# The expert's bias: from two matmuls per tile on TensorE to an addition on VectorE

### Which function is being tuned?

```python
p = softmax(maximum(h @ gate_W + gate_b, EPS))
_, topk_idx = top_k(p, 2)
w = maximum(p, 0.1); w = w / w_of_the_two_chosen.sum()
comb = where(topk_mask, w, 0)
y = einsum('bsd,edf->bsef', h, expert_W) + expert_b
x = x + gb * einsum('bsef,bse->bsf', y, comb) / 2
```

### What was edited?

The two matmuls that add the expert's bias at the end of each tile are gone, with the table `eone` and the small `ball8`. A table `brep` holds all eight biases in each of the 128 partitions, 16 KB per partition in bf16. One DMA on GpSimd's queue fills it from the f32 biases in DRAM, ahead of the first gather, because its place belongs to the attention part until that has ended. VectorE loads the expert's number into a register, adds the bias from PSUM into `ysb`, and scales `ysb` in a second instruction. PSUM is free after the first. To make room, `hg` goes from eight buffers to six, `ysb` from six to four, and gathers run four tiles ahead in place of five.

```diff
-NHG = 8
-NYS = 6
-AHEAD = 5
+NHG = 6
+NYS = 4
+AHEAD = 4
...
+    brep = at("brep", [128, NEXP, 2 * HID], U8, RE)
...
-            if i == 0: ...
-                t.wait_ge(d_bex, 16)
-                t.wait_ge(v_y, i - 1)
+                t.wait_ge(v_y, 2 * (i - 1) - 1)
...
-                t.matmul(halves(y)[h], hgT[i % 3][:, k, :], pieces[w][0],
-                         start=(k == 0), stop=False)
+                m = t.matmul(halves(y)[h], hgT[i % 3][:, k, :], pieces[w][0],
+                             start=(k == 0), stop=(k == NCHUNK - 1))
...
-            for h in range(2):
-                m = t.matmul(halves(y)[h], eone[n][0:NEXP, j:j + 1].to_broadcast([NEXP, 128]),
-                             halves(ball8)[h], start=False, stop=True)
             m.then_inc(t_y, 1)
...
+            if i == 0:
+                v.wait_ge(d_bex, 16)
+            v.reg_load(bias_of, eoff[n][0:1, j:j + 1])
+            ev = v.snap(bias_of, min_val=0, max_val=NEXP - 1)
+            bias = brep[:, bass.ds(ev, 1), :][:, 0, :].bitcast(BF16)
+            v.tensor_tensor(ysb[i % NYS], psAB[i % 2], bias, ALU.add).then_inc(v_y, 1)
+            v.wait_ge(v_y, 2 * i + 1)
-            v.scalar_tensor_tensor(ysb[i % NYS], psAB[i % 2], wsl[n][:, j:j + 1],
+            v.scalar_tensor_tensor(ysb[i % NYS], ysb[i % NYS], wsl[n][:, j:j + 1],
                                    gb2[n], ALU.mult, ALU.mult).then_inc(v_y, 1)
...
-        g.wait_ge(t_o, NU)
-        g.dma_start(ball8, dball).then_inc(d_bex, 16)
+        g.wait_ge(t_T2, NU)
+        g.wait_ge(v_x1, X1 * NU)
+        for k in range(2):
+            g.wait_ge(d_x1w[k], 16 * NT)
+            g.wait_ge(d_h2w[k], 16 * NT)
+        g.dma_start(brep.rearrange("p e f -> p (e f)").bitcast(BF16),
+                    dball.rearrange("(o e) f -> o (e f)", o=1)
+                    .to_broadcast([128, NEXP * HID])).then_inc(d_bex, 16)
         for i in range(AHEAD):
             gather(i)
```

More of the change, by code:

```diff
@@ L51 @@
 MID = 8
-RT_D, RT_M, RT_WT, RT_POS, RT_E, RT_OH, RT = 4, 10, 31, 37, 42, 42, 77
+RT_D, RT_M, RT_WT, RT_POS, RT_E, RT_OH, RT = 4, 10, 31, 37, 41, 41, 76
 ROW_AT = {8: 2, 13: 3, 19: 4, 22: 5}
@@ L131, in build_program @@
     gb2 = [at(f"gb2{n}", [128, HID], BF16, SC + 22528 + 2048 * n) for n in range(N_SEQ)]
-    ball8 = at("ball8", [NEXP, HID], BF16, SC + 26624)
-    ysb = [at("ysb0", [128, HID], F32, SC + 28672)]
+    ysb = [at("ysb0", [128, HID], F32, SC + 28672), at("ysb1", [128, HID], F32, SC + 12288)]
     WO_AT = SC + 2 * W16
@@ L142, in build_program @@
     h2T = at("h2T", [128, NCHUNK, 128], BF16, RE + 16384)
-    ysb += [at(f"ysb{i}", [128, HID], F32, RE + 4096 * (i - 1)) for i in range(1, NYS)]
+    ysb += [at(f"ysb{i}", [128, HID], F32, RE + 16384 + 4096 * (i - 2)) for i in range(2, NYS)]
+    brep = at("brep", [128, NEXP, 2 * HID], U8, RE)
     esb = at("esb", [128, 128], F32, RE + 8192)
@@ L183, in build_program @@
     eoff = [place_at(f"eoff{n}", [128, NJ], I32) for n in range(N_SEQ)]
-    eone = [place_at(f"eone{n}", [128, NJ], BF16) for n in range(N_SEQ)]
     assert START + top <= 229344, top
@@ L861, in place @@
             v.wait_ge(v_rt, b + 40)
-            v.tensor_scalar(eone[n], r.E, cc(C_P, 1), None, ALU.is_equal).then_inc(v_rt, 1)
             v.tensor_scalar(eoff[n], r.E, 0.0, None, ALU.add).then_inc(v_rt, 1)
@@ L892, in finish @@
             v.tensor_scalar(r.E, tab[:, 0:NJ], 0.0, None, ALU.is_equal).then_inc(v_rt, 1)
-            v.wait_ge(v_rt, b + 75)
+            v.wait_ge(v_rt, b + RT_OH + 33)
             v.scalar_tensor_tensor(idx[n], r.E, cc(C_P, 1), tab[:, 0:NJ],
@@ L905, in combine @@
                 v.wait_ge(d_y[ORDER[i - NYS][0]], 16 * NTH[i - NYS])
[L906 to L911, removed]
-                v.wait_ge(t_g, NU)
-            v.scalar_tensor_tensor(ysb[i % NYS], psAB[i % 2], wsl[n][:, j:j + 1],
+            elif i == 2:
+                v.wait_ge(t_g, NU)
+            if i == 0:
[3 more added lines that the diff above has]
+            bias = brep[:, bass.ds(ev, 1), :][:, 0, :].bitcast(BF16)
+            place = bass.RegisterHandle(v.lower_ap(bias).regref, v.engine)
+            v.tensor_tensor(ysb[i % NYS], psAB[i % 2], bias, ALU.add).then_inc(v_y, 1)
+            for reg in (place, v.get_value_cache().lookup(bias.offset.val.left).val, ev.val):
+                v.free_register(reg)
+            v.wait_ge(v_y, 2 * i + 1)
+            v.scalar_tensor_tensor(ysb[i % NYS], ysb[i % NYS], wsl[n][:, j:j + 1],
                                    gb2[n], ALU.mult, ALU.mult).then_inc(v_y, 1)
+        bias_of = v.alloc_register("bias_of")
         v.memset(onesb, 1.0).then_inc(v_one, 1)
@@ L1081, in scatter @@
             n, j = ORDER[i]
-            g.wait_ge(v_y, i + 1)
+            g.wait_ge(v_y, 2 * (i + 1))
             if i == 0:
```

### Where does the old version spend its time?

The page is one execution under the profiler, slowest core; times in us unless marked ns, Lnnn a source line. Parts: engine busy times, 40 slices in busy tenths (PEclk is TensorE's granted clock), DMA queues, the critical chain, the costliest instruction groups (busy, mean ns, idle before and its releaser), DMA issues.

```text
span 1178.2 us, 16775 instructions; the slowest of 8 cores (1171.4 to 1178.2 us)
## 1 busy us (share of the span) xinstructions
PE 973.3 (83%) x5558; PEld 460.5 (39%) x5558; DVE 547.5 (46%) x801; ACT 313.7 (27%) x420; POOL 228.5 (19%) x200
## 2 busy tenths in 40 slices
PE   3359999999999985699954586299789989989994
PEld 0025544545554532244421343145334434444441
DVE  0166565465621244588668988554123223222221
ACT  2013433343336622244321111211112212222220
POOL 3100000000000010000000000223356455555552
PEclk9989999999999997899977788599999999999997
DMA  9999254554313089855596444845598889888897
GB/s 213 247 218 204 78 92 103 111 109 102 86 20 53 1 152 202 173 179 173 152 190 147 134 154 160 179 81 102 112 163 166 158 142 180 165 160 162 166 172 115
DMA packets 59614, 167.19 MB, mean 142 GB/s; under 512 B 8064, under 2 KB 8064, under 8 KB 59536
## 3 DMA queue, kind: packets, MB, share of 16 engines
q0 software_dynamic: 35888, 95.03, 47.8%
q1 hardware_dynamic: 23648, 71.10, 19.8%
HBM read 132.11 MB, written 67.65 MB: 170 GB/s over the span
## 4 chain that ended last, share of the span: by engine, by line
DMA 38%; PE 38%; DVE 10%; issue 8%; SPq 2%; ACT 1%; POOL 1%; DVEq 0%; POOLq 0%; ACTq 0%
DMA out<-ysb,idx 25%; PE psA L358 9%; PE psB L358 9%; DMA xo<-x 6%; DMA WM<-wmod 4%; PE psC L418 3%; PE psA L418 2%; DVE xo L724 2%; PE psB L418 2%; PE psA L531 2%; DVE ffst L727 2%; DMA hg<-h2scr,idx 2%; PE psB L436 2%; DVE t L721 1%; PE psA L436 1%
## 5 line engine op out<-in xcount | busy, mean ns | idle before, releaser
L1089 POOL DMA_INDIRECT out<-ysb,idx x78 | 124.0, 1590 | 193.2 <-DMA out<-ysb,idx 155.2
L531 PE MATMUL psA<-EXP,hgT 128*128 x624 | 148.4, 393 | 1.9 <-ACT hgT L1049 1.6
L531 PE MATMUL psB<-EXP,hgT 128*128 x624 | 141.0, 379 | 0.6
L913 DVE SCALAR_TENSOR_TENSOR ysb<-psA,wsl,gb 128x1024 f32<-128x1024 f32 x39 | 50.1, 1283 | 155.3 <-PE psA L536 124.3
L358 PE MATMUL psA<-WK,H1T 128*128 128x512 bf16 x512 | 117.3, 383 | 0.0
L358 PE MATMUL psB<-WQ,H1T 128*128 128x512 bf16 x512 | 115.7, 379 | 0.0
L913 DVE SCALAR_TENSOR_TENSOR ysb<-psB,wsl,gb 128x1024 f32<-128x1024 f32 x39 | 50.1, 1284 | 129.1 <-PE psB L536 111.8
L1063 POOL DMA_DIRECT2D EXP<-expw x8 | 7.0, 886 | 445.5 <-PE psC L418 168.8
L531 PEld LDWEIGHTS psA<-EXP,hgT 128*128 128x128 bf16 x624 | 61.7, 101 | 72.3 <-issue 12.1
L531 PEld LDWEIGHTS psB<-EXP,hgT 128*128 128x128 bf16 x624 | 59.6, 98 | 65.9 <-issue 1.8
L1076 POOL DMA_INDIRECT hg<-h2scr,idx x78 | 77.3, 990 | 38.2 <-issue 19.4
(11 more groups left out here) (166 smaller groups left out, 1202.4 us busy)
## 6 DMA issues: line engine op xcount, KB each, us to landing
xb<-x SPq DMA_DIRECT2D x32, 512.0 KB, 6.1
xo<-x SPq DMA_DIRECT2D x32, 512.0 KB, 5.3
EXP<-expw POOLq DMA_DIRECT2D x8, 2048.0 KB, 38.4
out<-xo SPq DMA_DIRECT2D x32, 512.0 KB, 3.6
WM<-wmod SPq DMA_DIRECT2D x16, 512.0 KB, 28.2
WMB<-wmod POOLq DMA_DIRECT2D x4, 2048.0 KB, 21.1
h2scr<-h2b SPq DMA_DIRECT2D x32, 256.0 KB, 5.6
WK<-wk POOLq DMA_DIRECT2D x8, 256.0 KB, 20.4
```

Source lines behind the costliest of these rows:

```text
L531: t.matmul(halves(y)[h], hgT[i % 3][:, k, :], pieces[w][0], start=(k == 0), stop=False)
L913: v.scalar_tensor_tensor(ysb[i % NYS], psAB[i % 2], wsl[n][:, j:j + 1], gb2[n], ALU.mult, ALU.mult).then_inc(v_y, 1)
L1089: g.indirect_dma_start(dout[n], bass.IndirectOffsetOnAxis(idx[n][:, j:j + 1], 0), ysb[i % NYS], None, compute_op=ALU.add).then_inc(d_y[n], 16)
```

### What were the times without the change?

| | |
|---|---|
| median of 3 runs | 1182.57 us (1181.72 to 1184.0) |
| profiled execution, time | 1179.77 us |
| its span, slowest core (core 3) | 1178.2 us |
| PE busy | 973.3 us (83%) |
| DVE busy | 547.5 us (46%) |
| POOL busy | 228.5 us (19%) |
| DMA share, GB/s in 900 to 1000 us | 0.87, 163 |
| PE busy in 900 to 1000 us | 95.47 us |

### What did the forecast say?

It took two close limits: TensorE's 4.54 us per tile and, on the chain of waits, the serial additions to the output. Sum: 1182.6 + 16 - 4 + 2, about 1196 us, range 1184 to 1208.

### Faster or slower?

The kernel now needs 3.1% more time.

The changed kernel takes 1220.08 us (median of 4 runs, 1215.77 to 1221.54), the kernel before 1182.8 us beside it. The ratio is 1.031 (95% interval 1.028 to 1.034), 37.3 us more. The predicted 1196 us had the direction and less than half of the size. Executions in which half of the chip ran at a lower clock, near 1280 us, are left out of the medians and ratios.

A forecast was written before the change was run, and what follows sets the result against it.

The forecast's parts named there:

- 16 us for the table's DMA: Start of the stage: the 2048 KB load ahead of the first gather makes the first addition 12 to 20 us later.
- 4 us back from TensorE: Roughly ten tiles near the middle, where the matmuls are on the path: 3 to 5 us back.
- 2 us for VectorE's second operation and the smaller sizes: Delayed results, with shorter buffers and gathers four ahead, matter only where a result is late: 2 us for both.
- TensorE's saving lies beside the path: All 78 tiles: about 0.55 us less each, 43 us off TensorE, nearly all beside the chain of waits.
- the serial chain: Additions to the output, each starting when its sequence's previous one has landed (7.69 us apart), carry the late start to the end.

### Why was the prediction wrong?

The measured 1220.08 us lie above the range of 1184 to 1208 us around the forecast of 1196 us. Its sum was 16 us for the table's DMA, 4 us back from TensorE, and 2 us for VectorE's second operation and the smaller sizes. The first held, the second came to about 1 us, and the third, put at 2 us, measured 20.

The stage that changes handles 78 tiles: 12 of one sequence, then 66 "mixed" ones in which both sequences alternate. An "addition" here is the indirect DMA on GpSimd that adds a tile's result to the output. A ratio is a kernel's time divided by that of the kernel before on the same chip.

**TensorE's saving lies beside the path: right.** The forecast was that 0.55 us less per tile would bring almost nothing, since the additions to the output of one sequence follow each other. TensorE now hands over a tile in 3.90 us in place of 4.54, and no part of the stage is shorter. Even with VectorE cut back to its single operation, the bias left out and TensorE short, a mixed tile took 4.84 us, against 4.80 before. With the same smaller sizes and the old, longer TensorE tile it took 4.86 us, so the saving brought about 1 us over all mixed tiles, in place of the 3 to 5 us expected in the middle.

**The table's DMA delays the start by 12 to 20 us and the serial chain carries it to the end: right.** It took 20.7 us and the first gather landed behind it, after 20.28 us in place of 6.18. The first addition came 16.6 us later on the slowest cores; 14.1 us of that are the gather's. With a table of one row, loaded earlier, the ratio fell from 1.031 to 1.019, about 14 us.

**The second VectorE operation, shorter buffers and gathers four ahead cost 2 us together: wrong, this is the step that failed.** The mixed tiles take 332.1 us in place of 312.2, mean of the cores. The runs show that this is neither part by itself. The sizes alone (six buffers of rows, four of results, gathers four ahead) gave a ratio of 0.999. VectorE's bias with the old sizes and a small table gave 1.007. Both together, again with the small table, gave 1.019. And either half of the pair undone in the changed kernel, with its large table, recovers most: gathers five ahead brought 1.031 down to 1.015, a single VectorE operation without the bias brought it to 1.013, which is about what the table's delay is worth.

The trace shows how they meet. GpSimd issues gathers and additions in one order, and an addition waits there until its result is ready, so a late result also holds back the next gather. TensorE in its turn transposes the rows of tile X before it multiplies tile X - 1. The sequence gather, transposes, matmuls, VectorE, addition, next gather is therefore a lap, and with gathers four ahead one lap has to serve four tiles. GpSimd's timeline of the changed kernel shows one such lap, from the gather at 967.23 to the one at 989.55 us:

```profile
967.23 1.33 POOL L1078 DMA_INDIRECT hg<-h2scr,idx  x1 [0.27 <-issue]
968.83 1.59 POOL L1091 DMA_INDIRECT out<-ysb,idx  x1 [0.27 <-issue]
970.68 0.98 POOL L1078 DMA_INDIRECT hg<-h2scr,idx  x1 [0.27 <-issue]
973.03 1.58 POOL L1091 DMA_INDIRECT out<-ysb,idx  x1 [1.36 <-DMA out<-ysb,idx]
974.88 0.99 POOL L1078 DMA_INDIRECT hg<-h2scr,idx  x1 [0.27 <-issue]
979.40 1.60 POOL L1091 DMA_INDIRECT out<-ysb,idx  x1 [3.53 <-DMA out<-ysb,idx]
981.27 0.98 POOL L1078 DMA_INDIRECT hg<-h2scr,idx  x1 [0.27 <-issue]
987.69 1.59 POOL L1091 DMA_INDIRECT out<-ysb,idx  x1 [5.43 <-PE psT L511]
989.55 1.39 POOL L1078 DMA_INDIRECT hg<-h2scr,idx  x1 [0.27 <-issue]
```

and the chain of waits shows what filled it (start, us, what; DVEq is VectorE's register work):

```profile
967.23 8.47 DMA hg<-h2scr,idx
...
975.84 1.01 PE psT L511 x8
...
977.26 5.57 PE psB L530 x16
...
982.98 0.97 DVEq L906
...
984.22 1.23 DVE ysb L910
...
985.55 1.30 DVE ysb L914
...
987.69 1.59 POOL out L1091
```

The addition at 987.69 us waits for the result that ended at 986.85; the transposes that its row names are the view's guess, and the program has it wait for nothing but its result and the previous addition. That is 22.3 us for four tiles, 5.58 us each, where the serial additions before needed 4.80. VectorE's part, from 982.98 to 986.85 us, is 3.9 us; with the single operation it is 1.3 us and a start about 0.2 us after the matmuls. By the medians of each core's mixed tiles, a result is ready 3.4 us after its matmuls (0.75 us to the start, 2.61 us in the two operations) against 1.45 us (0.17 and 1.28). Divided by five, the same lap would be 4.46 us per tile, by estimate from these rows, and would stay below the pace that the additions set anyway. Not every tile runs this lap; the mean of the mixed tiles was 5.11 us. The lap also holds some 2 us of slower matmuls (5.57 us against 3.62 us), after TensorE had stood idle for the gather; with the single operation such matmuls were there too (5.33 and 5.72 us), and the tiles took 4.84 us.

**Main cause of the outcome:** of the 37.3 us, about 14 are the 2048 KB table that the first gather had to stand behind, and about 20 are the mixed tiles, where a VectorE result that comes some 2 us later meets gathers that run only four tiles ahead. Gathers five ahead alone, with the smaller buffers kept, gave back 14.3 of those 20 us. The few us left lie ahead of the mixed tiles and were not traced to a cause. What the second operation and the register each contribute was not run apart.

The prediction had the mechanism by its name: a later result "matters only where a result is late", and the smaller sizes make that likelier. What it lacked was the size of the slack, and its 2 us were worked out from no row. The trace of before shows that slack. A result ended there, and its addition was issued:

```profile
990.47 1.28 DVE L913 SCALAR_TENSOR_TENSOR ysb<-psB,wsl,gb 128x1024 f32<-128x1024 f32 x1 [3.26 <-PE psB L536]
...
998.99 1.58 POOL L1089 DMA_INDIRECT out<-ysb,idx  x1 [1.73 <-DMA out<-ysb,idx]
```

That result lay ready for 7.2 us. The median for the additions of 870 to 1150 us on all eight cores is 7.6 us, the least 2.0 us; where an addition waits for its result, it follows 0.9 us after it. With the smaller sizes alone the median falls to 3.1 us, and 11% of the additions follow within 1 us; in the changed kernel 21% do. With the old sizes and VectorE's bias, or with gathers five ahead again in the changed kernel, almost none do. So gathers four ahead use up most of the slack, and VectorE's later result meets what they leave: from 870 to 1150 us the additions of the changed kernel waited 38.1 us for their results, mean of the cores, and those of the kernel before 0 us.

### What carries over to other kernels?

Where one queue issues gathers and stores in program order, look for the lap from a gather through the engines to the store that lets the next gather go, and divide it by the distance of the gathers: it has to stay below the pace that otherwise limits the kernel, and each operation added to the lap must be charged against that. How much slack there is can be read before the change: the time from the end of each result to the issue of its store. Changes that use up the same slack are not priced separately; ratios of 0.999 and 1.007 alone became 1.019 together here. A large load that is put ahead of the first small gather on the same queue can hold that gather up until it has landed itself, here by 14.1 us, and behind it a serial chain passes the delay on to the end.

### What did the runs show of the hardware?

GpSimd's DMA instructions were held up by VectorE. In the kernel before, the 156 gathers and additions took 201 us on GpSimd, mean of the cores; in the changed kernel 220 us, and single gathers up to 2044 ns against a median of 988. Measured against their undisturbed 988 and 1586 ns, 18.8 of the 19.4 us more lie in the instructions that overlap VectorE's second operation, which reads `ysb` and the gate from SBUF; with that operation's first operand in PSUM the sum was 201.5 us again. The gathers and additions read their row numbers from SBUF. The Trainium skill, in "SBUF — State Buffer", section "Who interferes with whom", says that a VectorE instruction with two SBUF inputs contends with a GpSimd instruction that reads SBUF, and the trace agrees. On this kernel's time it hardly told: the ratio was 1.031 with the hold-up and 1.030 without, and only the first 12 tiles were 3.1 us quicker.

A DMA issued behind a large one on GpSimd's queue landed behind it: 20.28 us after its issue, against 6.18 us for the same gather before; the large one had taken 20.7 us. The Trainium skill, in "DMA: Bandwidth & Descriptors", section "Two DMAs through the same engine are not ordered", says that descriptors within one queue of one DMA engine start in order, which fits these numbers.

A register that finds VectorE's operand cost time of its own: from the end of the expert's matmuls to VectorE's start the median was 0.75 us, against 0.17 us for the operation without one. In this program the register is loaded only behind the wait for those matmuls, so the load lies on the path; loading it ahead of the wait was not tried.
